# Register waits of TensorE, VectorE and ScalarE without a semaphore increment behind them

### Which function is being tuned?

```python
# layer 0, once for the edges with row < col, once for those with row > col
logits  = leaky_relu(concat(xn[col], xn[row]) @ w_att + b_att)
attn    = masked_softmax(logits, mask)                 # over all edges
h       = attn * concat(xn[col], edge_attr_64)
h       = relu(ln(h @ w1 + b1)); h = relu(ln(h @ w2 + b2))
flow    = segment_sum(where(mask, h, 0), row, n)       # both directions are concatenated
x       = layernorm(x + concat(relu(ln(flow @ node_w + ..)) + relu(ln(xn @ self_w + ..)), x_split))
# layer 1
msgs    = tensor_product(x[col], edge_attr_4) + linear(x[col])
agg     = segment_sum(msgs, row, n)
x       = layernorm(x + x + tensor_product(x, agg) + linear(x))
```

### Which lines change?

On TensorE, VectorE and ScalarE the helper becomes `Holds`, a class in which a wait with a register no longer has the increment of `woken` behind it, so that the next instruction of the engine carries the wait. Three places, the waits ahead of both `bn_aggr` and one ahead of a transpose in the first nodes, go on as before through `wait_apart`. GpSimd and SyncE keep `Waits` in all stages.

```diff
+class Holds(Waits):
+    def wait_ge(self, sem, count):
+        if not isinstance(count, int) or count > 0:
+            self.eng.wait_ge(sem, count)
+
+    def wait_apart(self, sem, count):
+        Waits.wait_ge(self, sem, count)
...
-                    engine = Waits(dve, woken["dve"])
+                    engine = Holds(dve, woken["dve"])
...
-                engine = Waits(act, woken["act"])
+                engine = Holds(act, woken["act"])
...
-                engine = Waits(pe, woken["pe"])
+                engine = Holds(pe, woken["pe"])
...
-                    engine.wait_ge(x0t_ready, s.n(1, -1))
+                    engine.wait_apart(x0t_ready, s.n(1, -1))
                 nc.tensor.transpose(p_x0[h][0:M0, 0:P], x1[:, r, M1:M1 + M0], ident[:, :]).then_inc(x0_turned, 1)
...
-                engine.wait_ge(spread, s.n(1, 1))
+                engine.wait_apart(spread, s.n(1, 1))
                 V.bn_aggr(mv[:, r, :], bn[:, r, :]).then_inc(mv_ready, 1)
...
-                engine.wait_ge(bn_done, s.n(1, 1))
+                engine.wait_apart(bn_done, s.n(1, 1))
                 V.bn_aggr(mv[:, h, :], bn[:, h, :]).then_inc(mv_ready, 1)
```

### What does the profiler show before the change?

The page is one execution under the profiler, slowest core; times in us unless marked ns, Lnnn a source line. Parts: engine busy times, 40 slices in busy tenths (PEclk is TensorE's granted clock), DMA queues, the critical chain, the costliest instruction groups (busy, mean ns, idle before and its releaser), DMA issues. The chain is left out here.

```text
span 5503.0 us, 115391 instructions
## 1 busy us (share of the span) xinstructions
PE 4174.0 (76%) x23535; PEld 2778.4 (50%) x23536; DVE 4176.1 (76%) x9357; ACT 3146.0 (57%) x12311; POOL 3892.4 (71%) x3918
## 2 busy tenths in 40 slices
PE   1454444446988888888889877777777779989998
PEld 1333333335877777777778642323323235555554
DVE  6677777775877777777778667777777678888888
ACT  3111111114777777677767566666666567778777
POOL 2777777776867777667767247777777757777777
PEclk9777777777999999999999569999999988899888
DMA  8343333333323333333335123333333530000000
GB/s 308 120 121 110 115 117 112 120 101 88 106 87 92 88 89 91 88 89 88 92 88 79 33 91 104 108 107 107 108 103 108 107 26 5 4 5 5 4 4 5
DMA packets 272743, 471.01 MB, mean 86 GB/s; under 512 B 94695, under 2 KB 177754, under 8 KB 272298
## 3 DMA queue, kind: packets, MB, share of 16 engines
q0 software_dynamic: 115840, 243.64, 17.1%
q1 hardware_dynamic: 144454, 187.72, 11.5%
q10 hardware_dynamic: 12004, 34.83, 1.6%
HBM read 373.68 MB, written 92.28 MB: 85 GB/s over the span
## 5 line engine op out<-in xcount | busy, mean ns | idle before, releaser
L1075 POOL DMA_INDIRECT e_u<-u_table,e_rec x928 | 960.1, 1035 | 486.3 <-DVE e_v L1263 243.5
L1746 PE MATMUL m_p_q<-m_q,m_onehot 128*128 128x512 f32 x1856 | 905.7, 636 | 311.1 <-DVE mix_sum L1791 268.8
L1684 POOL DMA_INDIRECT m_q<-x_table,m_rec x928 | 896.9, 966 | 297.7 <-issue 272.0
L716 POOL DMA_INDIRECT records<-b_stage,b_islot x832 | 858.0, 1031 | 315.4 <-issue 207.0
L1746 PEld LDWEIGHTS m_p_q<-m_q,m_onehot 128*128 128x128 f32 x1856 | 358.3, 202 | 857.5 <-issue 855.7
L2051 ACT ACTIVATE f_prod<-f_p_u,f_agg 128x64 f32<-128x64 f32 x3136 | 681.1, 378 | 177.7 <-PE f_p_u L1964 163.3
L1791 DVE TENSOR_TENSOR mix_sum<-mix_sum,m_p_q 128x512 f32 x928 | 635.2, 685 | 174.2 <-DVE mix_sum L1791 112.5
L739 ACT COPY b_stage<-b_features 128x256 f32<-128x256 f32 x208 | 84.2, 405 | 961.4 <-DMA records<-b_stage,b_islot 909.4
L1214 ACT ACTIVATE e_h_t<-e_p_turn,gb 128x512 f32<-128x512 f32 x464 | 335.4, 773 | 400.5 <-PE e_p_turn L1121 400.5
L1700 ACT ACTIVATE m_q<-m_q,m_rec 128x160 f32<-128x160 f32 x928 | 320.9, 416 | 368.8 <-DMA m_q<-x_table,m_rec 368.1
L1964 PE MATMUL f_p_u<-f_w,f_x_t 64*128 64x512 f32 x784 | 479.5, 745 | 31.6 <-ACT f_prod L2051 29.3
(11 more groups left out here) (305 smaller groups left out, 9647.1 us busy)
## 6 DMA issues: line engine op xcount, KB each, us to landing
b_line_b<-edge_lines SPq DMA_DIRECT2D x52, 1024.0 KB
records<-b_pad_rec ACTq DMA_DIRECT2D x1, 33408.0 KB, 100.1
e_rec<-records SPq DMA_DIRECT2D x58, 576.0 KB
m_rec<-records SPq DMA_DIRECT2D x58, 576.0 KB
b_features<-in_edge_attr_dram SPq DMA_DIRECT2D x207, 128.0 KB
e_u<-u_table,e_rec POOLq DMA_INDIRECT x928
m_q<-x_table,m_rec POOLq DMA_INDIRECT x928
records<-b_stage,b_islot POOLq DMA_INDIRECT x832, 2.4
```

The lines of the kernel that those rows point to most:

```text
L716: nc.gpsimd.indirect_dma_start(dram["rec"], bass.IndirectOffsetOnAxis(ap=islot[0:rows, r, j:j + 1], axis=0), stage[0:rows, r, j, :], None) ...
L1075: nc.gpsimd.indirect_dma_start(u[:, r, j, :], None, dram["u"], bass.IndirectOffsetOnAxis(ap=index[:, q, j, R_COL:R_COL + 1], axis=0)).then ...
L1684: nc.gpsimd.indirect_dma_start(q[:, r, j, 0:QROW], None, dram["x1"], bass.IndirectOffsetOnAxis(ap=index[:, g, j, R_COL:R_COL + 1], axis=0))\
L1746: nc.tensor.matmul(p_q[s.slot(SUMS) * T + j][:, :], onehot[:, s.slot(SUMS), j, :], q[:, r, j, Q_X:QEND], start=True, stop=True).then_inc(s ...
```

### How long did it take before?

| | before |
|---|---|
| median of three runs | 5510.21 us (5500.13 to 5532.28) |
| the profiled execution | 5503.0 us span |
| TensorE matmul busy | 4174.0 us (76%) |
| VectorE busy | 4176.1 us (76%) |
| GpSimd busy | 3892.4 us (71%) |
| ScalarE busy | 3146.0 us (57%) |
| TensorE weight load busy | 2778.4 us (50%) |
| instructions | 115391 |

### Faster or slower?

Faster: a run takes 3.7% less time than it did.

The kernel after takes 5289.95 us (median of four runs, 5285.48 to 5294.4) against 5507.06 us before (median of four), a ratio of 0.9625 with a 95% interval of 0.9593 to 0.9657. The gain is 217 us; the forecast was 105 us, and the time lies just under the low end of the forecast range. The profiled executions are 5503.0 and 5292.7 us long, 210.3 us apart.

What follows compares the result with a forecast made beforehand. GpSimd was taken to fix 2350 us in the sort and second edges, with TensorE's idle gaps giving most of the gain elsewhere. 5510 less 70, 30 and 5 us gave 5405 us, range 5290 to 5490 us.

Steps and rivals of the forecast that it cites:

- The first edges' term: First edges: somewhat under half of TensorE's idle gap goes, 0.3 us in each of 232 steps, 70 us.
- The second nodes' term: Second nodes: a quarter of TensorE's idle time, in hops between engines, goes, 0.6 us a block, 30 us.
- The sort and the second edges do not move: Sort and second edges: GpSimd sets the pace and keeps its increments, so 2350 us of the kernel are fixed.
- the sum: Whole kernel: 5510 us less 70 (first edges), 30 (second nodes) and 5 (first nodes) makes 5405 us.
- The strongest way to the other side: Last stage: TensorE's clock at 0.80, not 0.87, adds 86 us; about 5543 us with half the gains; slower: 0.05.

### Why was the prediction too small?

The forecast was 5405 us, faster by 105 us; 5289.95 us were measured, 217 us faster. The direction was right and two stages stood nearly still as forecast. The first edges' term was mis-sized, 121.5 us in place of 70. The second nodes' term left out ScalarE's loop and the clock: 79.6 us in place of 30.

**The main cause.** An increment of its own behind each register wait makes many more instructions on three engines; the trace of before has 8296 of them on VectorE, 6396 on TensorE, 4168 on ScalarE. They cost time in two stages. In the first layer's edges they lengthened the chain that TensorE and VectorE hand to each other: the stage fell from 1783.3 to 1661.8 us, 58% of the gain. In the second layer's nodes the stage fell from 1026.5 to 946.9 us, 38% of the gain. There they made ScalarE's loop so long that it was fetched anew on every turn, which stops ScalarE, and TensorE's clock was low for 248 us in place of 90. With ScalarE's increments alone taken away that stage took 953.3 us; with VectorE's alone the edges took 1737.8 us, with TensorE's alone 1694.3 us. That the fetching is what pulls the clock down is inferred from where the falls lie; no run shortened that loop in another way.

**The sort and the second edges do not move.** Right for the second edges, 1227.0 us before and 1227.3 us after: GpSimd sets their pace. The sort gave 10.5 us, which the sum had at nothing. GpSimd's idle time ahead of its scatters that is put down to VectorE fell from 43.6 to 1.8 us, while its own issue there rose from 207.0 to 249.5 us. Of the ten kernels that were run, before, after and eight variants, the five that leave the waits of TensorE and VectorE in the sort as before took 1110.4 to 1113.0 us for it, the five others 1077.6 to 1102.2 us. So it depends on those two engines, and why by so different amounts stays open.

**In the first edges somewhat under half of TensorE's idle time goes, 0.3 us a step, 70 us.** Right in kind, too small in size: this term of the sum failed. The forecast reckoned with 1600 us for a stage of 1783 us, but above all with too small a share. TensorE's idle time in the stage fell from 187 to 65 us, so 65% of it went and not somewhat under half, and the median step went from 7.44 to 6.75 us; 121.5 us over 232 steps are 0.52 us a step. TensorE's increments alone were worth more than the forecast (89 us with only these taken away), and VectorE's count too, which the forecast left out: with TensorE's increments all in place, VectorE and ScalarE without theirs still gave 65 us. Most of the cost is that the instructions are there at all: with the waits at their instructions but as many increments moved behind each function the stage took 1738.1 us, so 76 of the 121.5 us are lost again. And with all increments kept but the latest of the node sum's four waits put last, TensorE's idle time ahead of the node sum fell from 104.3 to 19.4 us, while the stage gave 17 us; closing TensorE's own pause was not enough.

The fetching of loops, which counts in the second nodes, does not explain this gain. At each of the twelve turns TensorE, VectorE and ScalarE stop in this stage too, but before and after alike: from the branch back to the next semaphore or register instruction it is 3.90, 2.85 and 2.53 us before and 3.75, 2.84 and 2.57 us after (medians).

**In the second nodes a quarter of the idle time goes, in hops between engines, 0.6 us a block, 30 us.** This step failed, but not in the hops. The stage gave 79.6 us. The hops were near what was forecast: among the 40 blocks from the seventh to the 46th, those with the clock full throughout and no turn in them took 19.4 us before (ten blocks) and 18.95 us after (twenty), so about 0.5 us a block, which over 40 blocks is an estimate of 19 us. Together these 40 blocks took 836.9 us before and 764.1 us after, 73 us less. The other 54 us lie in the blocks with a turn of ScalarE's loop or with TensorE at its lower clock, which the sum put at nothing. The kernel before, at full clock and then in a block at the lower one, by stretch (length, busy us of TensorE, weight load, VectorE, ScalarE, GpSimd, clock, DMA share, GB/s):

```profile
4585.00:4604.00 19.00, 17.25 (x74) 9.04 (x74) 17.82 (x15) 16.21 (x75) 16.13 (x12) 1.00 0.02 6
4604.00:4636.00 32.00, 32.00 (x79) 17.80 (x79) 19.55 (x15) 18.36 (x81) 18.43 (x13) 0.52 0.02 6
```

The first stretch lies ahead of the loop, where no wait has an increment: 19.0 us, with VectorE busy 17.8 of them. Where TensorE is granted 1.2 GHz it is busy all the time, and a block takes about 30 us. How often that happens changed most: 248 us at the lower clock before, 90 us after, four blocks of about 30 us among the first 46 before and none after. Before, after, and in the six runs that took increments away, moved them or changed one order of waits, the stage's time rises with that figure: 953.3 us at 72, 946.9 at 90, 959.6 at 93, 1002.9 at 180, 1024.0 at 242, 1026.5 at 248, 1020.0 at 252 and 1052.4 at 318 us, nearly in order. Two of these, 1002.9 and 1026.5 us, have the same code in this stage, so single executions differ by as much as 24 us; the three short ones lie well below both.

ScalarE's loop of that stage covers four blocks and has 430 or 431 instructions with the increments and 356 without. At each of its nine turns, from the branch back to the next semaphore or register instruction, ScalarE's stream needs 2.4 to 2.6 us with 431 and 0.23 to 0.25 us with 356. ScalarE at one turn, before and then with ScalarE's increments alone taken away:

```profile
5278.05 0.61 ACT L2070 ACTIVATE f_fin<-f_p_m,f_off,f_inv 128x160 f32<-128x160 f32 x1
5278.42 0.72 ACT L2059 COPY f_o_t<-f_p_o 128x512 f32<-128x512 f32 x1
5280.63 5.01 ACT L2051 ACTIVATE f_prod<-f_p_u,f_agg 128x64 f32<-128x64 f32 x24 [1.49 <-PE f_p_u L1964]
```

```profile
5240.09 0.61 ACT L2084 ACTIVATE f_fin<-f_p_m,f_off,f_inv 128x160 f32<-128x160 f32 x1
5240.46 0.71 ACT L2073 COPY f_o_t<-f_p_o 128x512 f32<-128x512 f32 x1
5240.95 1.47 ACT L2065 ACTIVATE f_prod<-f_p_u,f_agg 128x64 f32<-128x64 f32 x6
```

One of the two instruction queues of the page shows the fetching; before, after, and with ScalarE's increments alone taken away:

```profile
q14 instruction: 303, 2.48, 0.2%
```

```profile
q14 instruction: 219, 1.79, 0.1%
```

```profile
q14 instruction: 245, 2.01, 0.1%
```

In the second nodes alone the packets are 56 before, 11 after, 11 with ScalarE's increments alone taken away, and 56 again with VectorE's or TensorE's alone taken away: five a turn, or none, and at a turn the first of them starts about 0.9 us behind the branch back. With the increments moved behind the functions, ScalarE's loop is 444 instructions long, there are 57 packets, and the stage takes 1020.0 us. The Trainium skill says this as a rule (Runtime: NRT & Kernel Launch, Instruction fetch mechanics): most engines hold 512 instructions, filled in blocks of 256, and a taken branch to a place outside of them stalls the engine for a fetch. By that rule a loop of 356 can lie in two blocks and one of 431 more easily spans three; the trace agrees, with 11 packets against 56. The same shows on VectorE in the second edges: its loop there has 358 instructions before and needs 0.27 us at a turn; with the increments moved behind the functions it has 374 and needs 3.2 us, with 70 packets in the stage in place of 16.

Most of the longer falls of the clock lie at these turns. In the seven kernels in which ScalarE's loop has 430 instructions or more, 29 falls inside the loop last over 20 us, and 24 of them begin within 7 us behind a turn, where a turn comes only every 80 to 100 us. In the three kernels with 356 there is no such fall in the loop. The kernel before fits this worst: of its four, one begins 1.4 us behind a turn, one at the loop's start, and two 23 and 62 us behind a turn.

**The strongest way to the other side is the clock, as TensorE could be granted less with its gaps filled.** The clock was the right thing to look at, with the wrong sign. It rose from 0.88 to 0.95 in that stage.

**What stays open** is the last link: why TensorE's clock falls for a block behind some of ScalarE's stops and not behind others, why a few long falls begin elsewhere, and whether the clock alone would give the gain. Filling TensorE's short pauses with work of no use, with all increments in place, went with 158 us (transposes) or 138 us (products) at the lower clock in place of 248, but the stage stayed at 1018 us, with four blocks of 28 to 30 us: such filling does not touch ScalarE's stop. In all ten kernels ScalarE stops at its turns where its loop has 430 instructions or more and not where it has 356; a loop made shorter in another way was not tried. So it is not shown apart how much of the 54 us comes from the stops and how much from the fewer instructions that ScalarE issues.

### What carries over to other kernels?

Semaphore and register instructions do not count as busy in a profile, but the engines issue them, and in a software pipeline with several waits in each function they can be a large part of an engine's stream (here the 8296 increments are a third of VectorE's instructions): count them per step and multiply by the distance from one to the next, not by their duration. Then compare the number of instructions in each engine's loop and the packets of the instruction queue per turn: here a loop that was fetched anew stopped its engine for over 2 us at every turn, and 75 instructions fewer of 431 ended that. In a stage in which the clock falls now and then, read the time of a block at full clock and the share of blocks that have it, not the mean idle time.

### What was not expected of the hardware?

- A semaphore instruction with an increment is shown with 51 ns on TensorE, and a semaphore or register instruction behind it starts after 151 ns; without an increment, after 106 ns.
- VectorE's loop in the second edges ran through its turns in 0.27 us with 358 instructions and stopped 3.2 us at each with 374.
- A stop of ScalarE of 1.6 us every 80 to 100 us went with stretches in which a block took 30 us in place of 19.
- Less idle time of TensorE alone did not raise its clock: with its increments alone taken away the second nodes had 318 us at 1.2 GHz, more than the 248 us before.
